# Three pieces of a hyperbolic panel weighed by VectorE, the others by TensorE in pairs

**Profile.** How to read it: one execution, slowest core, us unless ns; L and a number is a source line. 1 busy time by engine, 2 the same in 40 slices (tenths; PEclk the granted TensorE clock), 3 DMA queues, 4 the chain that set the end, 5 groups by cost and what they waited for, 6 DMA issues and landing times.

```text
span 1843.6 us, 21145 instructions
## 1 busy us (share of the span) xinstructions
PE 1621.5 (88%) x7360; PEld 1191.4 (65%) x7360; DVE 1420.2 (77%) x1365; ACT 975.2 (53%) x719; POOL 247.9 (13%) x226
## 2 busy tenths in 40 slices
PE   5779999798889859678779999999998999999996
PEld 0256667576667647567667888877755666577775
DVE  0369777589999998688759775799955877979887
ACT  0335556344444437355336765787745666656663
POOL 0000000000000007788860000000000000000110
PEclk9799999899989879898889999999999999999999
DMA  9977777400000009797587997999765777589992
GB/s 386 387 299 272 262 274 295 160 1 11 12 12 23 11 34 361 266 360 280 210 300 294 358 362 273 358 348 340 263 244 212 259 264 276 183 317 343 344 360 103
DMA packets 72534, 447.90 MB, mean 243 GB/s; under 512 B 9632, under 2 KB 14624, under 8 KB 21792
## 3 DMA queue, kind: packets, MB, share of 16 engines
q1 hardware_dynamic: 57024, 415.26, 59.9%
q10 hardware_dynamic: 11360, 23.53, 3.5%
q0 software_dynamic: 4096, 8.40, 1.4%
HBM read 436.67 MB, written 10.49 MB: 243 GB/s over the span
## 4 chain that ended last, share of the span: by engine, by line
PE 40%; DVE 23%; issue 12%; POOL 11%; ACT 4%; DMA 2%; DVEq 0%; ACTq 0%; POOLq 0%; SPq 0%; PEld 0%
PE ps L1156 17%; POOL gathered L402 9%; PE ps L1164 9%; DVE top_v L1047 8%; DVE top_i L1049 4%; PE ps L1120 4%; DVE low L731 4%; PE ps L1180 4%; PE ps L1185 2%; ACT high L439 2%; DVE low L711 2%; ACT high L448 1%; PE ps L1090 1%; DMA raw<-at 1%; DMA xr<-x_after 1%
## 5 line engine op out<-in xcount | busy, mean ns | idle before, releaser
L731 DVE TENSOR_TENSOR low<-raw,high 128x2048 fp32r<-128x2048 f32 x304 | 691.4, 2311 | 174.6 <-ACT high L439 115.2
L439 ACT ACTIVATE high<-raw 128x2048 fp32r<-128x2048 f32 x304 | 570.2, 1909 | 112.5 <-PE ps L1164 97.9
L1156 PE MATMUL ps<-high,xh 128*128 128x512 f32 x1280 | 411.7, 403 | 16.9 <-ACT high L439 13.7
L1156 PE MATMUL ps<-high,xl 128*128 128x512 f32 x1280 | 399.8, 394 | 0.0
L1164 PE MATMUL ps<-low,xh 128*128 128x512 f32 x1280 | 351.8, 397 | 49.3 <-DVE low L731 49.0
L1164 PEld LDWEIGHTS ps<-low,xh 128*128 128x128 f32 x1280 | 240.4, 190 | 115.3 <-DVE low L731 63.0
L1156 PEld LDWEIGHTS ps<-high,xh 128*128 128x128 f32 x1280 | 237.6, 191 | 110.0 <-issue 51.3
L1156 PEld LDWEIGHTS ps<-high,xl 128*128 128x128 f32 x1280 | 243.8, 190 | 52.9
L402 POOL DMA_INDIRECT gathered<-scaled_rows,ids x128 | 186.3, 1455 | 51.2 <-issue 38.7
L711 DVE TENSOR_TENSOR low<-raw,high 128x2048 fp32r<-128x2048 f32 x64 | 144.1, 2287 | 61.8 <-ACT high L448 60.7
L656 ACT ACTIVATE scores<-ps 128x1024 f32<-128x1024 f32 x128 | 122.2, 1027 | 124.6 <-DVE top_i L1049 92.5
(11 more groups left out here) (186 smaller groups left out, 1358.9 us busy)
## 6 DMA issues: line engine op xcount, KB each, us to landing
raw<-at SPq DMA_DIRECT2D x396, 1024.0 KB, 5.4
xr<-x_in ACTq DMA_DIRECT2D x12, 512.0 KB, 6.9
x_after<-t ACTq DMA_DIRECT2D x12, 512.0 KB, 6.1
xr<-x_after ACTq DMA_DIRECT2D x12, 512.0 KB, 6.0
scaled_rows<-t ACTq DMA_DIRECT2D x4, 512.0 KB, 3.2
gathered<-scaled_rows,ids POOLq DMA_INDIRECT x128, 6.1
out<-t ACTq DMA_DIRECT2D x4, 512.0 KB, 4.5
w_sb<-w ACTq DMA_DIRECT2D x6, 64.0 KB, 9.4
```

What stands on the lines that cost most here:

```text
L439: act.activation(high[:, q % HI], raw[:, slot_of(s, q)], ACT.Copy).then_inc(hi_ready, 1)
L731: TT(low[:, slot], raw[:, slot], high[:, q % HI].bitcast(F32), ALU.subtract).then_inc(lo_ready, 1)
L1156: mm(acc(p, i * BANK, BANK), x_part[:, at_tile + j, :], chunk(high[:, q % HI, j], i), start=(q, j) == (0, 0) and x_part is xh[b], stop=False)
```

**Old kernel.**

- time, median of 3 runs: 1846.41 us (1844.31 to 1848.64)
- the profiled execution: time, span: 1845.4 us, 1843.6 us
- PE busy: 1621.5 us, 88%
- DVE busy: 1420.2 us, 77%
- ACT busy: 975.2 us, 53%
- DMA: 447.90 MB, mean 243 GB/s

**Computes.**

```python
XW = mobius_matvec(W, X)
sq = jnp.sum(XW * XW, axis=-1, keepdims=True)
gamma = 2.0 / jnp.maximum(1.0 - sq, EPS)
nominator = A_hat @ (gamma * XW)
denominator = _clamp_abs(A_hat @ (gamma - 1.0))
two_mean = nominator / denominator
```

**Change tried.** In each panel pieces 5, 7 and 9 are weighed by VectorE: it multiplies each of their six 128x1024 tiles by a column of factors and adds them in one tile, `weighed_total`. TensorE adds that tile up over the partitions ahead of piece 11. Between the six passes VectorE waits for the pass before, and the low part of such a piece comes after its passes. TensorE weighs the other pieces ahead of every second piece, two at a time where both are its own. The first four and the last four pieces of the first panel, where the matrix is kept from the stage before, are weighed by TensorE as they were.

```diff
+WEIGHED_BY_DVE = (5, 7, 9)
...
+        weighed_total = at_byte("weighed_total", [PW], F32, d_at)
...
+        first_one, _ = place("first_one", [GROUP], F32)
...
         def weighed(p, q):
 
-            return PIECES * p - (PER_X if is_first(p) else 2 * PER_X) + q + 1
+            by_dve = sum(r <= q for r in WEIGHED_BY_DVE)
+            return ((PIECES - len(WEIGHED_BY_DVE)) * p - (PER_X if is_first(p) else 2 * PER_X) + q + 1) - by_dve
...
+            totals = Chain(dve, "totals_dve", JT * len(WEIGHED_BY_DVE) - 1)
+
+            def weigh_piece(p, q):
+
+                slot = slot_of(HYPER, q)
+                dve.wait_ge(loaded[slot], slot_use(HYPER, p, q))
+                dve.wait_ge(flag("gcn2_g"), q // PER_X + 1 if is_first(p) else PANELS)
+                if q == WEIGHED_BY_DVE[0]:
+                    totals.begin(p)
+                    dve.wait_ge(flag("total_used"), p + 1)
+                for j in range(JT):
+                    at_tile = JT * piece_at(HYPER, q) + j
+                    factor = g_col[:, at_tile:at_tile + 1]
+                    if (q, j) == (WEIGHED_BY_DVE[0], 0):
+                        done = TS(weighed_total[:, :], raw[:, slot, j], factor, None, ALU.mult)
+                    else:
+                        done = STT(weighed_total[:, :], raw[:, slot, j], factor, weighed_total[:, :], ALU.mult, ALU.add)
+                    if (q, j) == (WEIGHED_BY_DVE[-1], JT - 1):
+                        totals.end()
+                        done.then_inc(flag("total_weighed"), 1)
+                    else:
+                        totals.link(done)
+
             def low_part(s, p, q):
                 slot = slot_of(s, q)
                 dve.wait_ge(hi_ready, hi_count(s, p, q))
-                if s == HYPER and weighed_whole(p, q):
+                if s == HYPER and q in WEIGHED_BY_DVE:
+                    if q == WEIGHED_BY_DVE[-1]:
+                        dve.wait_ge(flag("total_weighed"), p + 1)
+                    else:
+                        dve.wait_ge(totals.sem, totals.per * p + totals.k)
+                elif s == HYPER and weighed_whole(p, q):
...
             def panel(s, p, done, dp):
                 for q in range(PIECES):
+                    if s == HYPER and q in WEIGHED_BY_DVE:
+                        weigh_piece(p, q)
                     if not kept(s, p, q):
                         low_part(s, p, q)
...
                     if s == HYPER:
-                        for ahead in range(0 if q == 0 else AHEAD, AHEAD + 1):
-                            if q + ahead < PIECES and (q + ahead < PIECES - PER_X or not is_first(p)):
+                        for ahead in range(0 if q == 0 else AHEAD, AHEAD + 2) if q % 2 == 0 else ():
+                            if q + ahead < PIECES and (q + ahead < PIECES - PER_X or not is_first(p)) \
+                                    and q + ahead not in WEIGHED_BY_DVE:
                                 weigh_piece(p, q + ahead)
+                        if q == WEIGHED_BY_DVE[-1] + 2:
+                            pe.wait_ge(flag("total_weighed"), p + 1)
+                            for i in range(CH):
+                                done = mm(ps[GROUP * i:GROUP * i + GROUP, E1:E1 + BANK], first_one[:, :],
+                                          chunk(weighed_total, i), start=False, stop=False, tile_position=(0, GROUP * i))
+                            done.then_inc(flag("total_used"), 1)
                     product(s, p, q)
```

More of the change, by code:

```diff
@@ L366, in _ @@
             pool.memset(g_parts[:, 2 * N // P:].bitcast(F32), 0.0).then_inc(flag("g_padded"), 1)
+            pool.memset(first_one[:, 1:], 0.0).then_inc(flag("g_padded"), 1)
+            pool.memset(first_one[:, 0:1], 1.0).then_inc(flag("g_padded"), 1)
             pool.sem_inc(g_used, TOP)
@@ L690, in _ @@
             dve.sem_inc(acc_free, 2)
-            for which in (xr_used, *(flag(n) for n in ("normed_acc", "hyper_den", "den_rows_up"))):
+            for which in (xr_used, *(flag(n) for n in ("normed_acc", "hyper_den", "den_rows_up", "total_used"))):
                 dve.sem_inc(which, 1)
@@ L1126, in weigh_piece @@
                 if q == 0:
-                    pe.wait_ge(flag("g_padded"), 1)
+                    pe.wait_ge(flag("g_padded"), 3)
                     pe.wait_ge(flag("den_rows_up"), 1 + p)
```

**Effect.** The kernel now needs 1.0% more time.

The changed kernel takes 1864.89 us, the median of 4 runs (1862.67 to 1867.32), against 1845.79 us before (4 runs, 1844.31 to 1848.64). The ratio is 1.0102 with a 95% interval of 1.0083 to 1.0121: slower by 19.1 us.

A forecast was written before the change was run, and what follows sets the result against it. VectorE's late low part of piece 11 was to hold up TensorE, which had set the pace: 12.4 us in three later panels plus 2.5 us in the first make 15 us, less 2 us for ScalarE waits: 1859 us, range 1848 to 1868.

The forecast's parts named there:

- TensorE's gain ends in waiting at piece 11: Later panels: VectorE's low part of piece 11 comes 4.4 us after its former use, so TensorE's earlier savings become waiting.
- TensorE's relief: Hyperbolic stage: three weighings fewer and fewer switches, less adding the tile, gain TensorE at most 4.1 us a panel.
- one saved change of 0.24 us: Behind piece 11 in a panel: only one more saved switch between weighing and products, 0.24 us, still counts for TensorE.
- The adding of the tile: TensorE adding up VectorE's tile in each panel: a cost of about 0.8 us, taken off TensorE's gain.
- the place decides: All six passes fall between pieces 5 and 9, where VectorE also finishes the panel before and idles only about 0.7 us.
- what the six passes add to VectorE's stretch: Six 128x1024 passes a panel: 7.0 us, 6.3 us more ahead of piece 11; three later panels lose about 4.1 us each.
- the first panel: First panel: of 7.0 us of passes about 2.5 us reach the xl tile, after VectorE's waits of 3.41 and 1.4 us.
- the 2 us taken off for waits on ScalarE that the passes might cover: VectorE's waits on ScalarE's replies: the passes may cover some, so 2 us come off the summed loss of 15 us.
- the way to a gain that it named, at 1838 us: Rival: passes slip into VectorE's waits on ScalarE, TensorE keeps half its 16 us: 1838 us; chance of faster 0.12.

**Why the prediction was right, and where its sizes were off.**

The forecast was 1859 us with a range of 1848 to 1868 and a chance of 0.79 for slower; 1864.89 us was measured, 19.1 us more than before. In what follows a low part is what VectorE computes from each of a panel's 16 pieces; TensorE needs it for the last four products of that piece.

**The main cause: six passes over 128x1024 a panel went to VectorE between the low parts of pieces 4 and 11, where it was busy for 31.5 of 33.45 us before, and it then set the pace in TensorE's place.** From the low part of piece 4 to that of piece 11 VectorE took 33.45 us before and 40.91 us after, and TensorE's start of a panel came every 72.2 us in place of 66.85 us. Without the passes, all of TensorE's work as changed, the kernel took 1833.2 us; with the passes and TensorE weighing all pieces too, two at a time, it took 1865.2 us, the same as the changed kernel. So the loss is the passes', and three weighed pieces fewer on TensorE brought nothing beside them.

**Right: TensorE's gain ends in waiting at piece 11.** The prediction set TensorE's relief (three weighings fewer, and fewer changes between weighing and products) at up to 4.1 us a panel and said that what it saves ahead of piece 11 only becomes waiting, since VectorE's low part of that piece was ready just 1.6 us before TensorE used it. Behind piece 11 it counted one saved change of 0.24 us, and from the use of that low part to the next panel it was 16.21 us before and 15.98 us after. In the trace after TensorE waits 2.81, 2.16 and 0.21 us in a panel where it had not waited for a low part at all. Most of this waiting comes ahead of piece 11, at pieces 7 and 10, where the prediction had none; its sum goes by piece 11 alone, and that is enough, since waiting done earlier is not done again there. With the passes left out the lead still binds: the panel came down to 64.6 us and no further, with a wait of 1.32 us at piece 11. The lead of 1.6 us, VectorE's start that came 0.4 us earlier and the saved change of 0.2 us make up the 2.2 us that it gave. The relief itself was somewhat less than 4.1 us: without that wait the panel would be 63.3 us, 3.6 us under before. The adding of the tile, put at about 0.8 us, took 1.0 us there, and the products behind it, like those behind a weighing, 2.0 us in place of 1.8 us.

**Right: the place decides.** The prediction rested the loss on passes that fall where VectorE also finishes the panel before. The same six passes for pieces 1, 2 and 3, ahead of a panel's first low part, where VectorE had been idle for 8.7 us, gave 1835.6 us, against 1845.3 us for the kernel before on the same chip (ratio 0.9944, 0.9927 to 0.9962); they were made in the three later panels only, and each of these took 63.8 us. With all pieces weighed by TensorE, two at a time, and no passes at all the kernel took 1838.8 us and a panel 64.7 us.

**Mis-sized: what the six passes add to VectorE's stretch.** They were put at 7.0 us, of which 6.3 us past the idle time, and at a loss of 4.1 us a panel. The measured stretch grew by 40.91 - 33.45 = 7.46 us and the panel by 5.3 us. The passes themselves were nearly right: 0.75 + 5 x 1.285 = 7.17 us. A multiply-and-add took 1.285 us where 1.23 us was taken from a pass with two tiles, and the multiply alone was cheaper, as expected. Most of the 1.16 us that the prediction missed is time around the passes. They stand in three groups; counted from the idle time ahead of a group to the start of the low part behind it, the groups take 7.96 us, 0.79 us more than the passes alone, and 0.58 us of this are three idle gaps of 0.19 to 0.20 us. Another 0.20 us is idle time that was counted as filled (0.7 us, where 0.50 us was), and 0.17 us are the passes themselves. Three panels make 3.6 us of the error of 6 us; the 2 us below, less 0.4 us for the first panel, make 1.6 us more, and the rest lies outside the panels of the stage. The Trainium skill has, in "VectorE: DVE Perf Modes", The perf-mode tier table, `tensor_scalar` on fp32 in a 2x mode and `tensor_tensor` on fp32 at 1x, and no row for a multiply-and-add. 0.75 us against 1.285 us is a factor of 1.7 and agrees in direction. The changed kernel's rows for the two (ns: least, median, most; then the starts):

```profile
L747 DVE TENSOR_SCALAR weighed_total<-raw,g_col x4: 745/746/753, 1365.4 to 1588.4; 128x1024 f32<-128x1024 f32 x4
...
L749 DVE SCALAR_TENSOR_TENSOR weighed_total<-raw,g_col,weighed_total x20: 1277/1285/1286, 1366.2 to 1609.8; 128x1024 f32<-128x1024 f32 x20
```

**Wrong, small: the 2 us taken off for waits on ScalarE that the passes might cover.** The passes with their gaps fill 2.26, 2.79 and 2.91 us of the third panel, 7.96 us together, and the stretch grew by 7.46 us: they covered 0.50 us, the one wait for ScalarE that VectorE had had there, and the prediction had counted that already. With this the way to a gain that it named, at 1838 us, falls too: the passes found no further gaps to slip into.

**Right in size: the first panel.** 2.5 us were forecast: 7.0 us of passes, less what VectorE had waited there for weighings (3.41 us and some 1.4 us), reach the xl tile, which ends VectorE's side work in this panel and for which TensorE waits at piece 12. Before, these waits are 0.86, 3.41 and 0.56 us; after, none is left, and TensorE reached piece 12 2.1 us later than before, counted from the start of the stage.

**What to carry to other kernels.**

Before work is moved from the engine that sets the pace, measure the lead of the other one at each place of the loop, not its mean: VectorE was busy for 52.75 of 66.85 us, yet its lead at piece 11 was 1.6 us. What TensorE saves ahead of that piece beyond the lead (and beyond what lets VectorE itself start earlier, 0.4 us here) is lost. Put the moved work where the idle time lies: at the start of a panel the passes left a panel of 63.8 us, at pieces 5 to 9 one of 72.2 us. To find out whether a relief is worth anything, run the added work without the relief as well; here the time with three weighings fewer on TensorE and the time without were the same, 1865 us.

**What the runs showed that was not expected.**

**Passes with a factor per partition were longer than passes with a constant.** A multiply-and-add with a constant took 1219 ns on 128x1024 in the trace before, and with a column of factors from `g_col` 1285 ns; a TENSOR_SCALAR with constants took 694 ns, and with the column 746 ns. The trace before has both kinds on other tiles, first the multiply-and-adds, with a constant and with a column (of `ident`):

```profile
L805 DVE SCALAR_TENSOR_TENSOR t<-t x4: 1218/1219/1225, 253.3 to 348.9; 128x1024 f32<-128x1024 f32 x4
...
L817 DVE SCALAR_TENSOR_TENSOR h_rows<-h_rows,ident,t x4: 1285/1285/1285, 266.0 to 360.7; 128x1024 fp32r<-128x1024 f32 x4
```

Then those with one tile, with a constant and with a column:

```profile
L977 DVE TENSOR_SCALAR t<-t x4: 693/694/695, 1448.0 to 1639.7; 128x1024 f32<-128x1024 f32 x4
...
L815 DVE TENSOR_SCALAR t<-t,ident x4: 753/753/754, 265.2 to 359.9; 128x1024 f32<-128x1024 f32 x4
```

Two sets of tiles give the same 1285 ns with a column, so the tiles hardly make the difference. But L805 and L977 take a maximum where the others multiply or add, and no run here changed the factor alone, so the reason is argued and not shown.

**TensorE's clock was lower after its new waits, without setting the time.** Stretches of the changed kernel's third panel (length, busy time of each engine, PEclk, DMA share, GB/s):

```profile
1498.79:1532.55 33.76, 30.96 (x172) 21.16 (x172) 28.51 (x36) 18.95 (x14) 0.00 (x0) 1.00 0.69 255
1532.55:1543.00 10.45, 10.45 (x48) 5.86 (x52) 10.01 (x10) 6.59 (x6) 0.00 (x0) 0.84 0.42 140
1543.00:1548.96 5.96, 3.81 (x24) 1.68 (x16) 5.74 (x20) 2.01 (x2) 0.00 (x0) 1.00 0.72 283
1548.96:1556.10 7.14, 6.93 (x21) 3.68 (x21) 6.76 (x12) 3.24 (x3) 0.00 (x0) 0.76 0.61 181
```

After the waits of 2.81 and 2.16 us the granted clock of the stretch is 0.84 and 0.76, a mix of the 2.4 GHz level and the 1.2 GHz one, and the pair of weighings behind the first wait takes 3.31 us, where the next pair takes 1.92 us. It shifts time from waiting to slow work: the wait for piece 11 is only 0.21 us because the work ahead of it ran slowly, and VectorE finishes the low part at the same time either way. In the second panel the clock stayed at 1.00 between the last two waits, and the wait for piece 11 was longer, with the panel as long as the third, 72.2 us:

```profile
1482.81 1.20 PE L1202 MATMUL ps<-low,xh 128*128 128x512 f32 x4 [1.80 <-DVE low L767]
```

That is why the waits of the third panel alone (5.2 us) do not make up the distance to the kernel with the passes at the start of the panel, where TensorE has nearly the same work: 72.2 us against 63.8 - 0.4 us, 8.8 us.

**The first panel gave back more than reckoned.** With no passes it took 74.5 us against 80.0 us before, where 2 to 3 us less were expected; TensorE reached piece 12 4.0 us earlier and took 21.4 us from there in place of 23.0 us. The 4.0 us are those of VectorE's xl tile, for which TensorE waits there in both kernels: it was begun 4.0 us earlier too, and VectorE's waits for weighings and for ScalarE's `high` on the way to it, 4.83 us before, came to 0.52 us. The 1.6 us lie in the first stretch behind piece 12's start: the same work took 6.54 us at a granted clock of 0.74 before and 4.96 us at 1.00 with no passes, after waits of 3.23 and 2.55 us. Why the clock fell after the one and not after the other stays open.
